# Four graph layers in one kernel: heads with PSUM intermediates and one K/V product, scores with ReLU on ScalarE and attention products in column halves

**Profiler page.** One profiled execution on the slowest core, in us unless ns is written; L12 is line 12 of the kernel. 1 busy time (PEld: TensorE's weight loads), 2 busy tenths in 40 slices (PEclk: granted clock), 3 DMA queues, 4 the chain that ended last, 5 costly groups with the idle time before them and its releaser, 6 DMA issues. The chain is left out here.

```text
span 5597.7 us, 71402 instructions
## 1 busy us (share of the span) xinstructions
PE 4338.6 (78%) x17681; PEld 2456.3 (44%) x17681; DVE 4399.0 (79%) x7837; ACT 2419.5 (43%) x7859; POOL 3409.8 (61%) x3159
## 2 busy tenths in 40 slices
PE   0577777699999969999766656666888777878786
PEld 0455555444444435666555532222333344444443
DVE  5788888788888879999888856666888666666665
ACT  0688878544444424555444422222333333333333
POOL 1666667576676620000277767776777577777776
PEclk9999999899999989999855555556999777676766
DMA  9433346444444429999643435544666322222221
GB/s 355 147 119 114 122 137 165 115 96 89 93 91 92 90 52 268 286 285 288 194 102 100 101 90 122 123 118 124 171 178 171 99 66 65 63 65 62 63 63 35
DMA packets 833416, 725.10 MB, mean 130 GB/s; under 512 B 535904, under 2 KB 543010, under 8 KB 832880
## 3 DMA queue, kind: packets, MB, share of 16 engines
q1 hardware_dynamic: 534000, 513.27, 31.7%
q0 software_dynamic: 101440, 90.01, 9.2%
q10 hardware_dynamic: 197568, 117.25, 6.8%
HBM read 450.28 MB, written 273.76 MB: 129 GB/s over the span
## 5 line engine op out<-in xcount | busy, mean ns | idle before, releaser
L1385 POOL DMA_INDIRECT df_hs<-u,keep_idx x392 | 394.0, 1005 | 821.0 <-POOLq L246 701.9
L899 POOL DMA_INDIRECT sc_xg<-t,keep_gather x392 | 439.6, 1122 | 254.3 <-issue 108.2
L805 POOL DMA_INDIRECT t<-keep_ptr_pay,keep_scat_ptr x392 | 405.0, 1033 | 297.1 <-POOLq L246 123.8
L1385 POOL DMA_INDIRECT hd_gat<-u,keep_idx x392 | 473.9, 1209 | 153.7 <-issue 112.5
L1910 POOL DMA_INDIRECT out_x<-hd_x,keep_scat_out x392 | 449.9, 1148 | 145.5 <-issue 118.7
L1385 POOL DMA_INDIRECT pr_gat<-sd,keep_idxsd x392 | 411.4, 1049 | 134.6 <-issue 119.1
L1385 POOL DMA_INDIRECT ml_gat<-u,keep_idx x392 | 398.3, 1016 | 144.7 <-issue 118.9
L1374 PE MATMUL at_ps_m<-at_vx,keep_msg_twice 128*128 128x512 f32 x784 | 362.8, 606 | 23.1 <-DVE at_vx L1265 23.1
L1068 PE MATMUL sc_ps_r<-sc_qx,keep_weights 128*64 128x512 f32 x784 | 357.4, 598 | 1.3 <-DVE sc_prod L980 1.3
L2050 PE MATMUL hd_ps_h<-keep_weights,hd_xb 128*128 128x128 f32 x784 | 245.2, 413 | 130.1 <-DVE hd_wn L1993 129.9
L682 ACT ACTIVATE den_dh<-den_dc,den_dn_rstd 128x64 f32<-128x64 f32 x1176 | 300.9, 335 | 102.8 <-DVE den_dn_rstd L232 102.7
(11 more groups left out here) (311 smaller groups left out, 12362.1 us busy)
## 6 DMA issues: line engine op xcount, KB each, us to landing
u<-den_dh SPq DMA_DIRECT2D x196, 256.0 KB
t<-tab_row ACTq DMA_DIRECT2D x98, 272.0 KB, 11.3
tab_x<-in_x SPq DMA_DIRECT2D x98, 256.0 KB
den_dx<-in_x SPq DMA_DIRECT2D x98, 256.0 KB
out_x<-den_dx SPq DMA_DIRECT2D x98, 256.0 KB
sc_et<-in_etype_row SPq DMA_DIRECT2D x98, 256.0 KB
at_v<-vt SPq DMA_DIRECT2D x196, 128.0 KB
at_et<-in_etype_row SPq DMA_DIRECT2D x98, 256.0 KB
```

Of the source, the lines that this page charges most:

```text
L805: pool.indirect_dma_start(pairs, bass.IndirectOffsetOnAxis(ap=e.scat_ptr[:, c:c + 1], axis=0), e.ptr_pay[:, c, :], None, bounds_check=NP * ...
L899: pool.indirect_dma_start(xg[i][:, u, :], None, e.T0, bass.IndirectOffsetOnAxis(ap=e.gather0[:, b.n, u:u + 1], axis=0), bounds_check=NP - ...
L1385: pool.indirect_dma_start(gat[i][:, u, :], None, table, bass.IndirectOffsetOnAxis(ap=idx_all[:, c:c + 1], axis=0), bounds_check=rows - 1, ...
```

**Old kernel.**

- median of three runs (lowest, highest): 5602.29 us (5597.21, 5603.98)
- profiled execution, its own time / its span: 5599.46 us / 5597.7 us
- busy, whole span: PE 78%, DVE 79%, ACT 43%, POOL 61%
- granted PE clock, whole span: 0.813
- `scores`, 1000 to 2100 us: one group takes 9.54 us (K/V product at 1500.35 and at 1509.89 us)
- `heads`, 4400 us to the end: 134 scatters of the 4 tiles of a group, and 133 gathers, start in 400 us (4900 to 5300 us)

**Task.**

```python
# layer 0, scores of the edges (4 node types, 8 edge types)
k = _typed_matmul(h, k_lin, node_type)
q = _typed_matmul(h, q_lin, node_type)
v = _typed_matmul(h, v_lin, node_type)
qW = jnp.einsum('nd,rde->rne', q, rel_att)
score = jnp.sum(qW[etype, dst] * k[src], axis=-1)
...
# layer 3, four heads
score = jnp.sum(k[src] * q[dst], axis=-1)
score = jnp.exp(jnp.clip(score / SCALE, -5.0, 5.0))
wv = segment_sum(v[src] * score[..., None], dst)
z = segment_sum(score, dst)
o = (wv / (z[..., None] + 1.0)).reshape(n, OH) @ Wo + bo
h = feats @ Wf + bf + o
out = h + layernorm(h) * gamma + beta
```

**Modification.** In `scores`: PE order is now transposes, row sums, K/V, Q, attention; the four attention products go in the order 0, 2, 1, 3 to two halves of the 128 PSUM partitions, so the elementwise product has 128 partitions and the transpose behind it adds the halves. The type slots are filled with `centred value x (one-hot x 1/std)`; the ReLU sits in ACT's copy out of PSUM, and the rows for `U1` get theirs by four ACT operations. K is copied twice. In `heads`: one product makes K and V (128 output rows); the exponentials `wz`, the reciprocal `rz` and the Newton term `rn` are in PSUM and not in SBUF; the sums of squares come from ACT; `1/std` comes from an exponential with scale -0.5; `ps_h` has two buffers.

```diff
 # scores, DVE
-        nrm.shift(v, xg[st.s][:, :, 0:D])
+        v.scalar_tensor_tensor(out=cent[st.n % 2][:, :, :], in0=nrm.over(nrm.sum), scalar=-1.0 / D,
+                               in1=xg[st.s][:, :, 0:D], op0=ALU.mult, op1=ALU.add).then_inc(nrm.centered, 1)
...
-        v.tensor_tensor(prod[:, :], ps_r[:, :], kv[g.s][0:D, :], ALU.mult).then_inc(prod_done, 1)
-    if st.on():
-        nrm.sumsq(v, st)
+    if st.on():
+        nrm.sumsq(v, st)
+        ...
+        v.tensor_tensor(prod[:, :], ps_r[:, :], kk[g.s][:, :], ALU.mult).then_inc(prod_done, 1)
...
-        nrm.recip(v, c, st)
-        nrm.relu_to(v, hid[st.s][:, :, :]).then_inc(h_done, 1)
+        c.link(v.reciprocal(inv[:, :], nrm.std[:, :]))
+        c.link(v.tensor_tensor(typed[:, :, :], onehot[:, :, :], inv[:, :].unsqueeze(2).broadcast_to([P, R, 4]), ALU.mult))
...
 # scores, ACT
-        a.copy(kv[b.s][:, :], ps_kv[:, :]).then_inc(kv_kept, 1)
+        a.copy(kk[b.s][0:D, :], ps_kv[0:D, :])
+        a.copy(kk[b.s][D:P, :], ps_kv[0:D, :])
+        a.copy(kv[b.s][:, :], ps_kv[D:P, :]).then_inc(kv_kept, 1)
...
-        a.copy(ht[:, 2 * side:2 * side + 2, :], ps_t[:, 2 * side:2 * side + 2, :]).then_inc(ht_kept, 1)
+        a.activation(ht[:, 2 * side:2 * side + 2, :], ps_t[:, 2 * side:2 * side + 2, :], ACT.Relu).then_inc(ht_kept, 1)
...
+        for u in range(TU):
+            m = a.activation(hid[d.s][:, u, :], cent[d.n % 2][:, u, :], ACT.Relu, scale=rstd[d.n % 2][:, u:u + 1])
 # scores, PE
-        for r in range(4):
-            m = pe.matmul(ps_r[:, :], e.W["att"][:, r * D:(r + 1) * D], qx[:, r, :], start=(r == 0), stop=(r == 3))
+        for r in (0, 2, 1, 3):
+            half = ps_r[(r // 2) * D:(r // 2) * D + D, :]
+            m = pe.matmul(half, e.W["att"][:, r * D:(r + 1) * D], qx[:, r, :], start=(r % 2 == 0), stop=(r % 2 == 1),
+                          skip_group_check=True)
...
 # heads
-        wz = [s.sb(f"wz{i}", [P, GE]) for i in range(U)]
-        rz = s.sb("rz", [P, GE])
-        rn = s.sb("rn", [D, GE])
+        ps_k, ps_v = ps_kv[0:D, :], ps_kv[D:P, :]
+        wz, inv = s.ps("wz", [P, GE]), s.ps("inv", [P, GE])
+        rz, rn = inv[0:D, :], inv[D:P, :]
+        H = 2
...
-        v.tensor_tensor(wz[i][0:D, :], vt[i][:, :], wz[i][0:D, :], ALU.mult).then_inc(wz_done, 1)
+        v.tensor_tensor(wz[D:P, :], vt[i][D:P, :], wz[D:P, :], ALU.mult).then_inc(wz_done, 1)
...
-        v.tensor_tensor_scan(wv[i][:, ::-1], same[i][:, ::-1], wz[i][:, ::-1],
+        v.tensor_tensor_scan(wv[i][:, ::-1], same[i][:, ::-1], wz[:, ::-1],
...
-        nrm.sumsq(v, g)
...
-        nrm.recip(v, ch, g)
+        v.wait_ge(nrm.rooted, g.n + 1)
...
-        a.activation(nrm.sq[:, :, :], ps_h[g.s][:, :, 0:D], ACT.Square).then_inc(nrm.squared, 1)
+        for u in range(TU):
+            m = a.activation(nrm.sq[:, u, :], ps_h[g.n % H][:, u, 0:D], ACT.Square, accum_out=nrm.ss[:, u:u + 1])
+        m.then_inc(nrm.summed, 1)
...
-        pe.matmul(ps_k[:, :], e.W["wk"][0:D, :], ht[:, :], start=True, stop=True).then_inc(k_ready, 1)
-        pe.matmul(ps_v[:, :], e.W["wv"][0:D, :], ht[:, :], start=True, stop=True).then_inc(v_ready, 1)
+        pe.matmul(ps_kv[:, :], e.wkv[0:D, :], ht[:, :], start=True, stop=True).then_inc(kv_ready, 1)
```

More of the change, by code:

```diff
@@ L317, in build @@
         e.bq8 = keep.sb("bq8", [P, 1])
+        e.wkv, e.bv_up = keep.sb("wkv", [P, P]), keep.sb("bv_up", [P, 1])
         e.bfo = keep.sb("bfo", [P, D])
@@ L512, in _ @@
                 link(v.tensor_scalar(e.bq8[:, :], e.W["bq"], 1.0 / 8.0, None, ALU.mult))
+                link(v.tensor_copy(e.wkv[:, 0:D], e.W["wk"]))
+                link(v.tensor_copy(e.wkv[:, D:P], e.W["wv"]))
+                link(v.tensor_copy(e.bv_up[D:P, :], e.W["bv"][0:D, :]))
                 v.wait_ge(cleared, UT)
@@ L864, in scores @@
         xg = [s.sb(f"xg{i}", [P, R, TW]) for i in range(U)]
-        hid = [s.sb(f"h{i}", [P, R, D]) for i in range(U)]
-        onehot = s.sb("onehot", [P, R, 4])
+        hid = [s.sb(f"h{i}", [P, TU, D]) for i in range(U)]
+        cent = [s.sb(f"cent{i}", [P, R, D]) for i in range(2)]
+        rstd = [s.sb(f"rstd{i}", [P, R]) for i in range(2)]
+        onehot, typed = s.sb("onehot", [P, R, 4]), s.sb("typed", [P, R, 4])
         hx = [s.sb(f"hx{i}", [P, R, 4, D]) for i in range(U)]
@@ L870, in scores @@
         qx = s.sb("qx", [P, 4, GE])
-        kv = [s.sb(f"kv{i}", [P, GE]) for i in range(U)]
-        prod = s.sb("prod", [D, GE])
-        lsum = s.sb("lsum", [P, TU, D])
+        kv = [s.sb(f"v{i}", [D, GE]) for i in range(U)]
+        kk = [s.sb(f"kk{i}", [P, GE]) for i in range(U)]
+        prod = s.sb("prod", [P, GE])
+        lsum = s.sb("lsum", [P, TU, P])
         lmajor, tmajor = s.sb("lmajor", [P, CH]), s.sb("tmajor", [P, CH])
@@ L877, in scores @@
         ps_t = s.ps("t", [P, 4, GE])
-        ps_q, ps_kv, ps_r, ps_l = s.ps("q", [P, GE]), s.ps("kv", [P, GE]), s.ps("r", [D, GE]), s.ps("l", [P, TU, D])
+        ps_q, ps_kv, ps_r, ps_l = s.ps("q", [P, GE]), s.ps("kv", [P, GE]), s.ps("r", [P, GE]), s.ps("l", [P, TU, P])
         nrm = s.norm("n", R)
@@ L884, in scores @@
         l_turned, rows_kept, l_out = s.sem("lt"), s.sem("rk"), s.sem("lo")
-        h_done, hx_done, turned, ht_kept, q_ready, kv_ready = [
+        u_done, hx_done, turned, ht_kept, q_ready, kv_ready = [
             s.sem(n) for n in ("h", "hx", "tu", "hk", "q", "kv")]
@@ L917, in body @@
                         if st.n not in LATE:
-                            wait(sp, h_done, st.n - (U - 1), e.sp_passed)
+                            wait(sp, ptr_c, st.n - (U - 1), e.sp_passed)
                             wait(sp, type_kept, st.n - (U - 1), e.sp_passed)
@@ L925, in body @@
                         sp.dma_start(edge_rows(e.XD, b.n * GE, TW), xg[b.s][:, TU:R, :]).then_inc(xd_out[b.s], 16)
+                    b = st.back(2)
                     if b.on():
-                        wait(sp, h_done, b.n + 1, e.sp_passed)
-                        sp.dma_start(edge_rows(e.U1, b.n * GE + EP), hid[b.s][:, 0:TU, :]).then_inc(h_out[b.s], 16)
+                        wait(sp, u_done, b.n + 1, e.sp_passed)
+                        sp.dma_start(edge_rows(e.U1, b.n * GE + EP), hid[b.s][:, :, :]).then_inc(h_out[b.s], 16)
                     b = st.back(3)
@@ L931, in body @@
                         wait(sp, kv_kept, b.n + 1, e.sp_passed)
-                        sp.dma_start(e.VT[:, bass.ds(b.n * GE, GE)], kv[b.s][D:P, :]).then_inc(v_out[b.s], 16)
+                        sp.dma_start(e.VT[:, bass.ds(b.n * GE, GE)], kv[b.s][:, :]).then_inc(v_out[b.s], 16)
                 run_groups(sp, body, U, 3)
@@ L949, in body @@
                     b, g = st.back(2), st.back(3)
-                    c = Chain(v, nrm.chain, st, 3)
+                    c = Chain(v, nrm.chain, st, 4)
                     def mask(r):
@@ L970, in body @@
                         c.join()
-                        nrm.shift(v, xg[st.s][:, :, 0:D])
+                        wait(v, u_done, st.n - 1)
+                        wait(v, hx_done, 2 * (st.n - 1))
+                        v.scalar_tensor_tensor(out=cent[st.n % 2][:, :, :], in0=nrm.over(nrm.sum), scalar=-1.0 / D,
+                                               in1=xg[st.s][:, :, 0:D], op0=ALU.mult, op1=ALU.add).then_inc(nrm.centered, 1)
                     if b.on():
@@ L991, in body @@
+                        v.wait_ge(nrm.rooted, st.n + 1)
+                        inv = rstd[st.n % 2]
+                        c.link(v.reciprocal(inv[:, :], nrm.std[:, :]))
+                        c.link(v.tensor_tensor(typed[:, :, :], onehot[:, :, :], inv[:, :].unsqueeze(2).broadcast_to([P, R, 4]), ALU.mult))
                         wait(v, turned, 2 * (st.n - (U - 1)))
                         for r in range(2):
[L993 to L996, removed]
@@ L997, in body @@
-                        m.then_inc(hx_done, 1)
+                            half = slice(r * TU, (r + 1) * TU)
+                            v.tensor_tensor(hx[st.s][:, half, :, :],
+                                            cent[st.n % 2][:, half, :].unsqueeze(2).broadcast_to([P, TU, 4, D]),
+                                            typed[:, half, :].unsqueeze(3).broadcast_to([P, TU, 4, D]),
+                                            ALU.mult).then_inc(hx_done, 1)
                         c.end()
@@ L1017, in body @@
                     if st.on():
-                        nrm.square(a, st)
+                        a.wait_ge(nrm.centered, st.n + 1)
+                        wait(a, nrm.summed, st.n)
+                        a.activation(nrm.sq[:, :, :], cent[st.n % 2][:, :, :], ACT.Square).then_inc(nrm.squared, 1)
                         a.copy(tmajor[:, bass.ds(st.n * TU, TU)], xg[st.s][:, TU:R, D]).then_inc(type_kept, 1)
@@ L1021, in body @@
                         keep(1)
+                    if st.on():
+                        nrm.root(a, st, e.C["eps"])
+                    if d.on():
```

(73 more changed lines are left out.)

18 lines of the change are left out of this document (6 added, 12 removed).

**After the run.** Run time went down by 2.9%.

The changed kernel takes 5434.88 us (median of 8 runs, 5426.86 to 5446.23) where the kernel before takes 5600.79 us (8 runs, 5595.61 to 5605.59): ratio 0.9707, 95% interval 0.9696 to 0.9717, so 2.9% faster. The profiled execution has a span of 5420.7 us and a granted clock of 0.804.

A forecast was written before the change was run, and what follows sets the result against it. The prediction took PE to bound scores (VectorE after the change) and GpSimd to bound heads. It subtracted 90 us for scores and 85 us for heads from 5602 us, giving 5427 us, range 5345 to 5510 us.

The forecast's parts named there:

- 90 us from the scores stage: In scores, a group was to fall from 9.54 to 8.6 us, taking about 90 us off the kernel.
- 85 us from heads: In heads, a group was to fall from 11.8 to 10.9 us, taking about 85 us off the kernel.
- the strongest way to the other side: Column halves do not overlap (scores +45 us), heads stays tied to its loop (+10 us): 5655 us; chance of slower 0.05.
- PE binds scores, the eight passes fall to about 2.0 us, the wider row sum costs 0.1 us: In scores, PE's attention products were to fall from 3.65 to about 2.0 us, bringing PE to about 8.0 us a group.
- DVE then binds, at 8.6 us a group: In scores, VectorE, busy 8.5 us a group before, was to become the limit and set a group at 8.6 us.
- The ReLU off VectorE and the new order: In scores, VectorE was to lose the 0.69 us ReLU and gain about 0.2 us a group.
- the 7.5 us that were forecast as its most: In scores, ScalarE was to gain about 2.5 us a group but stay below 7.5 us.
- GpSimd binds heads, and VectorE operations with two SBUF tensors slow it: In heads, GpSimd never waits; its indirect DMAs take 0.97 us undisturbed, up to 1.48 us beside such VectorE operations.
- The excess of the descriptor making: In heads, slowed indirect DMAs cost GpSimd 1.6 us too much a group, of which perhaps 1.2 us would go.
- The loop between VectorE and PE shrinks, and will sometimes bind: In heads, this loop, 10.4 to 13.8 us before, was to shrink but sometimes bind, with a group at 10.9 us.

**Why the prediction was right, and where its reason was not.**

The forecast was 5427 us (5345 to 5510), 90 us from the scores stage and 85 us from heads; measured were 5434.88 us, 80.9 us and 90.8 us. (Both terms were worked out as 0.9 us x 98 groups, which is 88 us; and the outcome named as the strongest way to the other side adds up to 5657 us and not 5655.) The main causes are two. In scores PE was full (99% busy) and the attention products on the two column halves of the array run at the same time: 1.94 us for eight passes instead of 3.65 us. With these products put back one behind the other and everything else as changed, PE was full again at 9.50 us per group and the kernel took 5499.62 us. In heads GpSimd was full with making descriptors, and VectorE operations with two inputs in SBUF slowed it. With only the exponentials, the reciprocal and the Newton term back in SBUF the gathers took 1.26 us instead of 1.02 us and the kernel 5518.88 us.

- "PE binds scores, the eight passes fall to about 2.0 us, the wider row sum costs 0.1 us": right, 1.94 us, and 0.60 instead of 0.46 us for the row sum. The forecast took it from two products on row halves in the dense stage, which overlap as well (four passes in 1.13 us, where four that fill the rows take 1.98 us). The Trainium skill says the same under "TensorE: Matmul & The Clock Gate", Part 3: small products whose output starts at other PSUM partitions fall into other column groups and run concurrently. The rows agree, for halves of 64 columns and 128 rows in float32; here the factor is 3.65 / 1.94 = 1.9.

- "DVE then binds, at 8.6 us a group": this step failed, though the number came out (8.70 us, 46 groups in 400 us); that is luck. The sum had left GpSimd out of scores. A group has six indirect DMAs on average; at 1.15 us each with 0.3 us of issue they need 6 x 1.45 = 8.7 us, hidden under PE's 9.54 us before, when GpSimd still waited 48 us in 400 for VectorE's ReLU. In the changed kernel GpSimd is busy or issuing for 395 of 400 us, and VectorE waits up to 2.9 us for gathered rows. With 48 of these DMAs moved to the dense stage, scores lost 53 us, PE was 96% busy and VectorE 95%: a group then took 8.2 us (49 in 400 us), so VectorE's own limit, with its waits, is no higher than that and not 8.6. GpSimd was full even then. The kernel as a whole took only 22 us less (5412.92 against 5434.88 us), since the dense stage grew by 37 us. GpSimd's 1.15 us have the same cause as in heads: between 1200 and 1900 us of the changed kernel 80 of 482 descriptor makings begin under the multiplication that fills the type slots, which reads two SBUF tensors, and take 1.73 us on average, where an undisturbed one takes 1.00 us. What one of those tensors in PSUM would bring here was not tried.

- The ReLU off VectorE and the new order were counted as 0.5 us of a VectorE that would bind. They matter more than that: with the column halves alone, put into the kernel before, the time was 5570.96 us and scores only 31 us shorter, since VectorE was then full (92% busy, the rest waiting for ScalarE's square root). The halves alone give 31 us, the rest of the scores change without them 12 us, together 81 us. ScalarE's work grew from 4.1 to 6.5 us a group (its busy share times the length of a group), below the 7.5 us that were forecast as its most.

- "GpSimd binds heads, and VectorE operations with two SBUF tensors slow it": right. Putting the three tiles back in SBUF cost 86.5 us of the 90.8 us of the stage, so this is nearly all of it. The excess of the descriptor making was put at 1.6 us a group (by the undisturbed 0.97 us of the forecast it is 1.7 us) and was to fall by 1.2 us; it fell by 4 x (1.210 - 1.024) + 4 x (1.158 - 1.127) = 0.87 us. This term was mis-sized: what is left of the excess sits in the scatters (1.127 us, undisturbed 0.97 us), and the scan of the features, which still reads two SBUF tensors, meets them. In the changed kernel:

```profile
4964.30 1.28 DVE L1982 TENSOR_TENSOR_SCAN hd_xb<-hd_same,hd_xb,hd_xl 128x512 f32<-128x512 f32 x1 [1.57 <-PE hd_ps_h L2076]
```
```profile
4963.18 0.99 POOL L1933 DMA_INDIRECT out_x<-hd_x,keep_scat_out  x1 [0.30 <-issue]
4964.47 1.89 POOL L1933 DMA_INDIRECT out_x<-hd_x,keep_scat_out  x1 [0.30 <-issue]
4966.66 0.97 POOL L1933 DMA_INDIRECT out_x<-hd_x,keep_scat_out  x1 [0.30 <-issue]
```

  The scatter that starts under the scan takes 1.89 us, its neighbours 0.99 and 0.97 us. Over 4350 to 5350 us 81 descriptor makings begin inside such a scan, at least 0.1 us after its start and 0.3 us before its end, and each of them ends 0.77 to 0.83 us after the scan does, wherever in the scan it began. GpSimd is thus held up until the scan is over; at a rate shared between the two, a making that began early would have ended earlier. The scan that reads the exponentials from PSUM delays none: the 145 makings that overlap it take 0.99 to 1.02 us, and with the exponentials in SBUF 84 of them take 1.91 us on average. The Trainium skill ("SBUF — State Buffer", section "SBUF: two separate sides") describes a pair of SBUF ports that GpSimd and VectorE, when VectorE has two SBUF inputs and GpSimd's instruction reads SBUF, hold in turn for a whole instruction. The trace agrees as far as VectorE holds up GpSimd.

- "The loop between VectorE and PE shrinks, and will sometimes bind": wrong. With a second K/V product, a reduction and a reciprocal put back as dummies the kernel took 5417.7 us, no more than without. So the single K/V product and the sums of squares on ScalarE save work that nobody waited for. The forecast had 11.8 us a group less 1.2 us for the excess, and took 10.9 us to leave 0.3 us for the loop; measured were 11.1 us (721 DMAs in 1000 us, eight a group). The loop that did not bind made up for most of the excess that stayed, so the number of heads, too, is partly luck. One K/V tile and two `ps_h` buffers, however, free the PSUM that the other tiles need: six tiles and two buffers of `ps_h`, each of 512 float32 per partition, now stand where five and three stood.

**What to carry to other kernels.**

When the full engine of a stage is relieved, add up every other engine again, with the ones that only issue DMAs: here GpSimd, 70% busy beside a full PE, was the next limit, and the forecast had named VectorE. On a GpSimd that is full of indirect DMAs, look first at which VectorE operations read two SBUF tensors; one operand in PSUM can be worth more than taking instructions away. And products with 64 output rows that are added up anyway can go to the two halves of the PSUM partitions in turn, if the consumer can add the halves at little cost (here 0.14 us of PE and two more copies on ScalarE per group).

**What the runs showed of the hardware that was not expected.**

- More work made heads a little faster. With the dummies PE's granted clock in heads is 0.76 against 0.68, the scatters take 1.070 us against 1.127 us, and the stage 10.6 us less. The traces show where the scatters gain: only 51 of 364 take over 1.3 us against 77 of 361, since fewer descriptor makings begin under the feature scan, and later in it (67 makings at a median of 0.59 us after its start, against 81 at 0.49 us). Whether the scan moved because of VectorE's added operations or of PE's higher clock was not tried, and the two kernels are 0.4% apart.
- The granted clock of heads differs between kernels that compute the same: 0.64 with the three tiles in SBUF, 0.68 as changed, 0.76 with the dummies. The full level is 2.4 GHz, and PE is busy for 767, 777 and 824 us in 1000. GpSimd stays the full engine at all three, with 790, 776 and 761 us busy and its issue beside it.
- A scan with one input in PSUM is as fast on VectorE as with both in SBUF (1.26 and 1.27 us), and ScalarE's exponential is a little faster when its result goes to PSUM (0.58 against 0.62 us).
